# A transformer layer: 13 of 48 weight blocks quantised in another stage, a reordered prologue, and other buffers and banks at the stage ends

### What does this kernel compute?

```python
def attn(x):                       # x is layernorm(x)
    q, k, v = split(x @ w_qkv + b_qkv)              # q and v also get a rank-16 term, times 2
    p = softmax(q @ k.T / 8)
    return (p @ v) @ w_proj + b_proj

def weight_quant(w):               # one scale for a whole matrix
    scale = 1.0 / clip(mean(abs(w)), 1e-5)
    return clip(round(w * scale), -1.0, 1.0) / scale

def act_quant(x):                  # one scale for a token
    scale = 127.0 / clip(max(abs(x), axis=-1), 1e-5)
    return clip(round(x * scale), -128.0, 127.0) / scale

bitlinear = lambda x, w: act_quant(x) @ weight_quant(w).T
x = x + attn(layernorm(x))
h = layernorm(x)
x = x + bitlinear(silu(bitlinear(h, w_gate)) * bitlinear(h, w_up), w_down)
```

### Which lines change?

1. Of the 48 units 35 stay in the attention (windows 14 to 28, at steps 9 and 12, and at step 3 of every third window). For a unit at step 3 the third pass stands at step 8, behind the eviction there. The other 13, all of `w_down`, are quantised in the first gate-and-up stage of s = 0 (11) and in the projections behind it (2): the scaling by ScalarE, the two other passes by VectorE, with loads, buffers and stores of their own.
2. Prologue of s = 0: the weights of v are loaded as two halves, the first one ahead of the other weights. The v matmuls of the first half of the channels run one tile behind the transposes, those of the second half seven; before, both ran six behind. The first fold uses PSUM bank 2 in place of 6.
3. The last down stages: the transposes of the quantised h stand right behind the chunk they follow, instead of one chunk later; two more of them use banks 4 and 5; where banks come free late, the chunk begins with k = 2 and 3.
4. The layernorm of s = 1 has four input buffers in place of two, with loads and statistics one or two tiles further ahead.
5. The projection hands over to the feed-forward part after 20 half tiles in place of 21, and the stores of the attention's result are issued two bias additions behind.

```diff
-TERN_W0 = 14
-TERN_AT = [16 * w + t for w in range(TERN_W0, 30) for t in (4, 9, 12)]
-PJ_FIRST = 29 * 16 + 6
-NPJ = 21
+TERN_W0, NA = 14, 35
+TERN_AT = [16 * w + t for w in range(TERN_W0, 29) for t in ((3, 9, 12) if w % 3 == 0 else (9, 12))]
+HOST_AT = (1, 5, 7, 11, 13, 17, 19, 23, 25, 27, 29)
+HOST_PJ = (23, 27)
+RELOAD_AT = (0, 4, 10, 16)
+NH = len(HOST_AT) + len(HOST_PJ)
+PJ_FIRST = 29 * 16 + 8
+NPJ = 20
-LAG = 6
+LAG = (1, 7)
...
+    def h_load(e, x):
+        if x < NH:
+            if x >= 2:
+                e.wait_ge(*at("wtn", NA + x - 2, 1))
+            landed(e.dma_start(out=wsh[:, x % 2, :], in_=WF[NA + x]), f"wsh{x % 2}", x)
...
                 for j in range(2):
+                    v_load(e, s, j)
                     t_load(e, j)
                     landed(e.dma_start(out=wqk[:, j, 1, :], in_=WK[j]), f"wk{j}", s, j)
                     if j == 0:
-                        v_load(e, s)
+                        e.wait_ge(*at("xs3", s, 3))
...
+                    if s == 0 and g == 0 and n in HOST_AT:
+                        h_scale(e, HOST_AT.index(n))
...
+    def h_scale(e, x):
+        e.wait_ge(*at(f"wsh{x % 2}", x))
+        if x == 0:
+            e.wait_ge(*at("wmean", "r"))
+        mark(e.activation(wsh[:, x % 2, :], wsh[:, x % 2, :], AF.Identity, scale=cl(c_wr + 2), bias=cl(c_mag)),
+             "wha", x)
...
                     if s == 0 and n in TERN_AT:
-                        wtern(TERN_AT.index(n))
+                        wtern(TERN_AT.index(n), False)
+
+                    if s == 0 and (n - 5 if kt == 8 else n) in TERN_AT and kt != 3:
+                        wtern(TERN_AT.index(n - 5 if kt == 8 else n), True)
...
+                    if s == 0 and g == 0 and n in HOST_AT:
+                        h_tern(e, HOST_AT.index(n))
...
+    def h_tern(e, x):
+        i = NA + x
+        e.wait_ge(*at("wha", x))
+        if x >= 1:
+            e.wait_ge(*at("wtn", i - 1))
+        mark(e.tensor_scalar(wth[:], wsh[:, x % 2, :], MAGIC, 1.0, ALU.subtract, ALU.min), "wtn", i, 1)
+        if x >= 2:
+            e.wait_ge(*at(f"th{x % 2}", x - 2))
+        e.wait_ge(*at("wtn", i, 1))
+        mark(e.tensor_scalar(wqh[:, x % 2, :], wth[:], -1.0, None, ALU.max, saturate=False), "wtn", i)
...
             for m_ in range(16):
                 d_chunk(e, s, NG - 2, m_)
-                if m_ > 0:
-                    h_t(e, s, NG - 1, 2 * m_ - 2)
-                    h_t(e, s, NG - 1, 2 * m_ - 1)
-            h_t(e, s, NG - 1, 30)
-            h_t(e, s, NG - 1, 31)
+                h_t(e, s, NG - 1, 2 * m_)
+                h_t(e, s, NG - 1, 2 * m_ + 1)
...
-        for k in range(GT):
+        late = (m_ == 8 and g == NG - 2) or (m_ == 0 and g == NG - 1)
+        for k in (2, 3, 0, 1) if late else range(GT):
```

More of the change, by code:

```diff
@@ L49 @@
 NWS, NWQ = 4, 3
-TERN_W0 = 14
+TERN_W0, NA = 14, 35
 SUM_AT = [16 * w + t for w in range(14) for t in ((4, 9, 11, 13) if w % 2 == 0 else (4, 9, 12))][:NU]
-TERN_AT = [16 * w + t for w in range(TERN_W0, 30) for t in (4, 9, 12)]
-assert len(SUM_AT) == len(TERN_AT) == NU
-PJ_FIRST = 29 * 16 + 6
-NPJ = 21
+TERN_AT = [16 * w + t for w in range(TERN_W0, 29) for t in ((3, 9, 12) if w % 3 == 0 else (9, 12))]
+assert len(SUM_AT) == NU and len(TERN_AT) == NA
+HOST_AT = (1, 5, 7, 11, 13, 17, 19, 23, 25, 27, 29)
+HOST_PJ = (23, 27)
+RELOAD_AT = (0, 4, 10, 16)
+NH = len(HOST_AT) + len(HOST_PJ)
+assert NA + NH == NU
+PJ_FIRST = 29 * 16 + 8
+NPJ = 20
 XT_UNIT = 28
@@ L140, in build_once @@
     xd = sb("xd", [128, 2, GT, 512], F32, J1)
-    xs = [sb("xs0", [128, 5, C], F32, B), sb("xs1", [128, 2, C], F32, J2)]
+    xs = [sb("xs0", [128, 5, C], F32, B), sb("xs1", [128, 2, C], F32, J2),
+          sb("xs2", [128, 2, C], F32, E)]
     xn = sb("xn", [128, 2, C], BF16, J2 + 8192)
     xis = sb("xis", [128, GT, C], BF16, J2)
+    wsh = sb("wsh", [128, 2, 2048], F32, A + 40960)
+    wqh = sb("wqh", [128, 2, 2048], F8, A + 57344)
+    wth = sb("wth", [128, 2048], BF16, A + 61440)
     wtmp = sb("wtmp", [128, 2048], BF16, J2)
@@ L264, in sp @@
                     gate_up(e, s, 0, k - 1)
+            if s == 0:
+                h_load(e, 0)
+                h_load(e, 1)
             for ti in range(2 * GT, KT - 2):
@@ L272, in sp @@
                     x_rows(e, s, KT - 1)
[L273 to L278, removed]
+                for n in range(32):
+                    if g + 1 < NG and n in RELOAD_AT:
+                        reload(e, s, g + 1, RELOAD_AT.index(n))
+                    if n % 4 == 3 and n // 4 + 2 < FW:
+                        gate_up(e, s, g, n // 4 + 2)
+                    if s == 0 and g == 0 and n in HOST_AT:
+                        h_load(e, HOST_AT.index(n) + 2)
                 if g > 0:
@@ L288, in sp @@
                 e.wait_ge(*at("gu", s, NG - 1, 31))
-                landed(e.dma_start(out=bvb[:], in_=BVB), "bvb_in", s + 1)
                 e.wait_ge(*at("xtr", s, KT - 1))
                 e.wait_ge(*at("xi", s, KT - 1))
-                x_load(e, s + 1, 0)
-                x_load(e, s + 1, 1)
+                for i in range(4):
+                    x_load(e, s + 1, i)
+                landed(e.dma_start(out=bvb[:], in_=BVB), "bvb_in", s + 1)
             for m in range(16):
                 down(e, s, NG - 1, m)
-                if s + 1 < BL and m >= 2:
+                if s + 1 < BL and m >= 4:
                     x_load(e, s + 1, m)
@@ L313, in x_load, with x_slot @@
             e.wait_ge(*at("xn", s, i - n))
-        landed(e.dma_start(out=xs[s][:, i % n, :], in_=X[s * N + i * 128:s * N + (i + 1) * 128, :]),
+        landed(e.dma_start(out=x_slot(s, i), in_=X[s * N + i * 128:s * N + (i + 1) * 128, :]),
                f"xs{i % n}", s, i)
     def x_slots(s):
-        return 5 if s == 0 else 2
+        return 5 if s == 0 else 4
+    def x_slot(s, i):
+        x = i % x_slots(s)
+        if s == 0:
+            return xs[0][:, x, :]
+        return xs[2][:, x, :] if x < 2 else xs[1][:, x - 2, :]
     def f_load(e, kind, j):
@@ L348, in gate_up @@
             if s == 0:
-                for i in range(NU - NWQ, NU):
+                for i in range(NA - NWQ, NA):
                     e.wait_ge(*at(f"tq{i % NWQ}", i))
@@ L377, in down @@
         if g == 0 and m == 0:
+            if s == 0:
+                e.wait_ge(*at(f"th{(NH - 2) % 2}", NH - 2))
+                e.wait_ge(*at(f"th{(NH - 1) % 2}", NH - 1))
             e.wait_ge(*at("pj", s, KT - 1, 1))
@@ L429, in pool @@
                             t_store(e, i - NU)
-                if w // 4 == NP - 1:
-                    g = w % 4
-                    for k in range(GT):
[L434 to L442, removed]
+                if w == NWIN - 4:
+                    for ti in range(NPJ // 2):
+                        bias_add(e, s, ti)
+                        x2_store(e, s, ti - 1)
+            x2_store(e, s, NPJ // 2 - 1)
+            bias_add(e, s, NPJ // 2)
+            bias_add(e, s, NPJ // 2 + 1)
+            if s == 0:
+                for x in range(len(HOST_AT)):
+                    h_store(e, x)
+            for ti in range(NPJ // 2, KT):
+                x2_store(e, s, ti)
+                if ti + 2 < KT:
+                    bias_add(e, s, ti + 2)
+            if s == 0:
+                for x in range(len(HOST_AT), NH):
+                    h_store(e, x)
             for g in range(NG):
@@ L450, in pool @@
                 if g == 1 and s + 1 < BL:
-                    v_load(e, s + 1)
+                    v_load(e, s + 1, 0)
+                    v_load(e, s + 1, 1)
     def t_load(e, j):
@@ L460, in t_store, with h_store @@
         landed(e.dma_start(out=tern_dst(i), in_=wtq[i % NWQ][:]), f"tq{i % NWQ}", i)
+    def h_store(e, x):
+        e.wait_ge(*at("wtn", NA + x))
+        landed(e.dma_start(out=tern_dst(NA + x), in_=wqh[:, x % 2, :]), f"th{x % 2}", x)
     def q_store(e, j):
@@ L464, in q_store, with v_load @@
         landed(e.dma_start(out=SQ[j], in_=wqk[:, j % 2, 0, :]), f"sq{j % 2}", j)
-    def v_load(e, s):
-        landed(e.dma_start(out=wv[:].rearrange("p a b -> p (a b)"), in_=WV), "wv_in", s)
+    def v_load(e, s, h):
+        landed(e.dma_start(out=wv[:, :, h * 512:(h + 1) * 512], in_=WV[:, :, h * 512:(h + 1) * 512]),
+               f"wv{h}", s)
     def bias_add(e, s, ti):
@@ L517, in act @@
                         xt_copy(e, s, 0, GT - 1, 4)
+                    if s == 0 and g == 0 and n in HOST_AT:
+                        h_scale(e, HOST_AT.index(n))
+                if s == 0 and g == 0:
+                    for x in range(len(HOST_AT), NH):
+                        h_scale(e, x)
             for b in range(32):
@@ L596, in dve, with vevict @@
         for s in range(BL):
-            def vevict(i):
-                for h in range(2):
+            def vevict(i, halves=(0, 1)):
+                for h in halves:
                     hs_ = slice(h * 512, (h + 1) * 512)
@@ L612, in fold @@
             def fold(j):
```

(56 more changed lines are left out.)

32 lines of the change are left out of this document (13 added, 19 removed).

### What did one profiled run look like?

The page is one execution under the profiler, slowest core; times in us unless marked ns, Lnnn a source line. Parts: engine busy times, 40 slices in busy tenths (PEclk is TensorE's granted clock), DMA queues, the critical chain, the costliest instruction groups (busy, mean ns, idle before and its releaser), DMA issues.

```text
span 2942.0 us, 46091 instructions; the slowest of 8 cores (2931.5 to 2942.0 us)
## 1 busy us (share of the span) xinstructions
PE 2766.8 (94%) x15810; PEld 1147.0 (39%) x15957; DVE 1640.9 (56%) x2444; ACT 1520.3 (52%) x1780; POOL 176.8 (6%) x176
## 2 busy tenths in 40 slices
PE   4999988888999999999989999999999999999998
PEld 2433322222344444444444333333334444444443
DVE  5577778778665836535454233333366573662541
ACT  2388876766532524313320888888853252341330
POOL 0000011112301000000000000000040100000000
PEclk9999999999999999999999999999999999999999
DMA  7387766655723242342352000000063324232223
GB/s 194 113 249 233 235 214 203 208 179 178 195 97 122 83 147 86 109 129 86 119 190 58 14 9 8 8 8 1 30 194 100 115 94 136 86 115 94 101 94 108
DMA packets 93790, 348.85 MB, mean 119 GB/s; under 512 B 10112, under 2 KB 10112, under 8 KB 78720
## 3 DMA queue, kind: packets, MB, share of 16 engines
q1 hardware_dynamic: 74944, 282.44, 29.9%
q0 software_dynamic: 18624, 63.45, 7.5%
HBM read 308.10 MB, written 50.33 MB: 122 GB/s over the span
## 4 chain that ended last, share of the span: by engine, by line
PE 78%; DVE 9%; issue 7%; DMA 4%; ACT 1%; DVEq 0%; POOL 0%; SPq 0%; ACTq 0%; POOLq 0%
PE ps_all L1077 28%; PE ps_all L1202 14%; PE ps_all L1016 8%; PE ps_all L994 7%; PE ps_all L930 7%; PE ps_all L999 6%; PE ps_all L923 3%; PE ps_all L1141 3%; DVE dsb L668 2%; PE ps_all L1177 2%; DMA xs<-x 2%; DVE wst L688 1%; DVE wtmp L690 1%; DVE dsb L662 1%; DVE qk L609 1%
## 5 line engine op out<-in xcount | busy, mean ns | idle before, releaser
L491 ACT ACTIVATE exps<-ps_all 128x1024 bf16<-128x1024 f32 x1024 | 1004.8, 1021 | 332.7 <-PE ps_all L1016 328.6
L1077 PE MATMUL ps_all<-gus,xi_fm 128*128 128x512 fp8e4 x4096 | 917.9, 379 | 3.2 <-DVE hbuf L753 3.2
L510 ACT ACTIVATE silu<-ps_all,col 128x512 f32<-128x512 f32 x256 | 175.9, 687 | 773.7 <-PE ps_all L1077 773.4
L1077 PEld LDWEIGHTS ps_all<-gus,xi_fm 128*128 128x128 bf16 x4096 | 391.5, 98 | 443.5 <-issue 7.1
L1202 PE MATMUL ps_all<-ds,hi_fm 128*128 128x512 fp8e4 x2048 | 453.5, 381 | 7.4 <-DMA ds<-s_d 3.8
L1016 PE MATMUL ps_all<-qk 64*128 64x512 bf16 x2048 | 402.1, 389 | 7.9 <-ACT exps L491 4.6
L994 PE MATMUL ps_all<-exps,v_tm 128*64 128x512 bf16 x2048 | 408.3, 395 | 0.0
L999 PE MATMUL ps_all<-exps,oneb 128*64 128x512 bf16 x2048 | 395.9, 383 | 0.8 <-DVE dsb L662 0.8
L930 PE MATMUL ps_all<-xn_fm,wqk 128*128 128x512 bf16 x909 | 275.1, 389 | 54.5 <-DVE qk L609 35.8
L1202 PEld LDWEIGHTS ps_all<-ds,hi_fm 128*128 128x128 bf16 x2048 | 198.8, 98 | 241.1 <-issue 13.4
L1016 PEld LDWEIGHTS ps_all<-qk 64*128 64x128 bf16 x2048 | 99.0, 93 | 430.8 <-issue 428.9
(11 more groups left out here) (93 smaller groups left out, 1691.8 us busy)
## 6 DMA issues: line engine op xcount, KB each, us to landing
wst<-w_ffn SPq DMA_DIRECT2D x96, 1024.0 KB, 7.4
gus<-s_g SPq DMA_DIRECT2D x64, 512.0 KB, 3.7
gus<-s_u SPq DMA_DIRECT2D x64, 512.0 KB, 4.6
ds<-s_d SPq DMA_DIRECT2D x128, 256.0 KB, 2.9
xs<-x SPq DMA_DIRECT2D x32, 512.0 KB, 5.5
xr<-x SPq DMA_DIRECT2D x32, 512.0 KB, 5.3
s_x<-xr POOLq DMA_DIRECT2D x32, 512.0 KB, 5.0
rl<-s_x SPq DMA_DIRECT2D x32, 512.0 KB, 4.8
```

What stands on the lines that cost most here:

```text
L491: mark(e.activation(exps[:, n % 4, :, :], PS[:, 2 * (n % 2):2 * (n % 2) + 2, :], AF.Exp, scale=ASCALE), "ex", s, n)
L510: mark(e.activation(silu[:, n % 2, :], PS[:, 2 * (n % 2), :], AF.Silu, scale=cl(c_gs + (g % 2) * GT + k)), "si", s, g, n)
L1077: m = e.matmul(PS[:, 2 * (n % 2) + u, :], xi_fm[:, g % 2, cc, k * 128:(k + 1) * 128], gus[:, fw % 2, u, cc * 512:(cc + 1) * 512], start=cc ...
```

### How fast was the old version?

| what | value |
|---|---|
| median of 3 runs (lowest, highest) | 3090.79 us (2946.05, 3262.96) |
| the profiled execution: time, span | 2943.57 us, 2942.0 us |
| TensorE busy | 2766.8 us (94%) |
| VectorE busy | 1640.9 us (56%) |
| ScalarE busy | 1520.3 us (52%) |
| mean granted TensorE clock, this core | 0.991 |
| chain of work that ended last | TensorE 78%, VectorE 9%, issue 7%, DMA 4%, ScalarE 1% |
| TensorE's waits for the q and k evictions (L609), by waiting line | 35.8 us (L930), 12.4 us (L984), 9.7 us (L980) |
| the middle one of the three quantising passes (L690), mean | 1269 ns |

### What was predicted before the run?

TensorE was taken to bound nearly every stage, with VectorE holding it up where the change acts. The terms summed as 2943.6 - 40 - 8 - 6 + 5 = 2895 us, with a range of 2868 to 2938 us.

### Did it help?

The kernel now needs 1.6% less time.

The changed kernel takes 2899.91 us (median), the kernel before 2946.42 us (median of ten runs, where the table above has three). The ratio is 0.9841, with a 95% interval of 0.9829 to 0.9853: 1.6% faster. Both medians count all runs, while ratios and readings leave out executions, or the cores of a die, that ran at a lower clock and took longer (up to 3276.84 us).

The account below looks back on a forecast made before the run.

Parts of the forecast that it names:

- Step 1: Attention of the first sequence: quantising costs about 65 us; fewer eviction waits and a recovered clock save 40 us.
- most units out of the way: Attention of the first sequence: most units leave from ahead of step 8; part of the 40 us saving.
- 13 fewer: Attention of the first sequence: 13 of 48 units leave altogether; part of the same 40 us saving.
- The forecast's rival: Units at steps 9 and 12 delay step 0's eviction; hosted units cost TensorE 2 to 3 us each; near 2960 us.
- Step 2: Prologue, 20 to 40 us: work on v starting at tile 1 fills part of TensorE's idle time, saving 8 us.
- Step 3: Down stages at the end of the sequence: better order and buffers save some 6 us over both sequences.
- Step 4: Gate-and-up stage: the added VectorE and ScalarE passes for 11 units fit; late products cost 5 us.

### Why the prediction held

The forecast was 2895 us in a range of 2868 to 2938 us, within 2% as the likeliest; measured were 2899.91 us, 1.6% less than before. The main cause is in the attention of the first sequence, which fell from 676.0 to 629.1 us: ten of its windows no longer have any quantising work in VectorE's queue between the normalisation and the eviction at step 8, for which TensorE waits. These ten alone went from 209.0 to 174.6 us. (The last of them has no such eviction; it gave only 1.2 us.)

**Step 1: quantising costs 65 us and 40 of them go, by fewer waits for the evictions at step 8 and a recovered clock.** Right in mechanism, too small in size: 46.9 us. With the quantising put back as it was, and all else changed, the attention took 674.9 us. The 65 us were well read: the sixteen windows that quantised took 66.6 us longer than the same windows of the second sequence (350.9 against 284.3 us), and after the change 19.9 us longer (301.0 against 281.1 us). The waits for q and k evictions between 400 and 740 us fell from 40.7 to 15.8 us, to 39% and not to a quarter as forecast, and the granted clock rose from 0.95 to 0.99, where 1.00 is 2.4 GHz and half of it the lower level. What the clock adds can be read from two neighbouring windows before (core 7), with the same three units each; the granted clock is the third number from the end:

```profile
499.40:519.80 20.40, 17.42 (x114) 5.39 (x112) 17.05 (x16) 15.63 (x17) 3.84 (x5) 1.00 0.56 182
519.80:542.40 22.60, 19.62 (x116) 5.80 (x114) 17.76 (x16) 15.48 (x16) 2.71 (x3) 0.85 0.81 257
```

The first took 20.4 us at 1.00, the second 2.2 us more at 0.85, for the same matmuls. Each has one wait of 2.98 us for an eviction. So where the clock falls behind such a wait, the window loses more than the wait; why it fell in the second and not in the first these runs do not show. The Trainium skill ("TensorE: Matmul & The Clock Gate", section "What's actually happening") says that the share of clock pulses let through is set by how busy TensorE has recently been; the trace agrees for the kernels before and after, the one with more idle time having the lower clock (busy for 206.9 of 240 us at 0.95, and for 224.2 at 0.99, core 7), but it is no rule from case to case, as the last section shows.

The forecast took "most units out of the way" and "13 fewer" as one thing and did not ask which of them it was. The answer is: each is worth little alone. The order with all 48 units gave 9.8 us of attention, 13 units fewer with a whole one still ahead of step 8 gave 8.0 us, both together 45.8 us. Two deadlines explain this. In an undelayed window of 17.3 us the normalisation leaves VectorE idle for only 0.17 us before the eviction of step 8 is due, and the rest of the window takes two units (three passes of 1.28, 1.23 and 1.23 us each) with 0.19 us to spare. The first deadline: a whole unit ahead of step 8 misses it whatever the mean load. With VectorE busy for 168 of 240 us TensorE waited as long as with 196 us (32.9 and 35.7 us). A split one misses it by its two passes: put back into the ten windows it cost 13.8 us. Nothing ahead of it meets it. The second deadline is the eviction at step 0: with all 48 units and one split in each window, its third pass and two whole units come between the two evictions, and TensorE waited twice in most windows, 1.65 us at step 8 and 0.80 us at step 0. 48 units over 16 windows are three in each, and the rows show no room for a third (0.19 us are left, a unit takes 3.7 us; three behind step 8 were not run). 35 over 15 windows let ten windows do with two. So the smaller number is what lets the order work.

The forecast's rival, that the pair of units behind step 8 would delay the eviction at step 0 so that the waits only move, did not come about in the windows of two units, with 0.19 us to spare. It did in part where three are left: those windows took 18.6 to 22.4 us in place of 17.3 us, most with a wait at both ends.

The Trainium skill ("VectorE: DVE Perf Modes", section "The perf-mode tier table") gives 1227 ns for a tensor_scalar of 2048 f32 values and 693 ns for bf16 ones. The trace agrees on the first (1227 ns for the second pass after the change). The third pass reads bf16 and writes fp8 and took 1225 ns (mean of 35), so in this kernel it costs as much as an f32 pass.

**Not in the forecast by itself: window 29.** It held the last three units and the first projections together and took 33.0 us; now it has no unit and takes 23.2 us. The other start of the projections is not what shortened it: with that start and the three units put back it took 35.5 us. From window 29 to the first gate-and-up product the time fell from 93.5 to 85.7 us, and with the quantising put back it was 93.8 us. These 7.8 us, beside 39.2 us of windows 14 to 28, are about what step 1 fell short by. No later stage hung on the last unit: it was quantised 68 us before the gate-and-up stage began, and not just before it, and is now 89 us before it.

**Step 2: 8 us in the prologue.** Right in kind, 5.1 us in size. TensorE was busy for 7.80 us from 20 to 40 us in place of 2.88 us, and that difference of 4.9 us is close to the gain. With the old order of prologue and v weights put back into the changed kernel, the first exponential came at 126.9 us in place of 118.4 us and the kernel took 2909.09 us; that form starts 3.4 us later than the kernel before, so the 5.1 us size the term. The start stayed bound by the arrival of data: TensorE's first long wait was 16.8 us for the first normalised tile and is now 16.5 us for the first half of the v weights, with the DMA engines at 0.99 and above in both.

**Step 3: 6 us from the down stages.** 4.6 us between the second gate-and-up stage and the second sequence's attention, 0.4 us at the end of the kernel, where one projection more is done behind the attention than before (some 1.9 us, by the first such stage with nothing hosted, 136.7 against 134.8 us). In the 160 us of the first sequence's last down stages TensorE stood for 7.9 us on core 7, against 9.3 us on that core before and 11.8 us on core 4, from which the forecast was read. Right within what the cores differ by. The parts (order of the transposes, banks, input buffers) were not run one by one, so which of them gave the 5 us is not shown.

**Step 4: 5 us for hosting 13 units.** Undersized: the stage went from 134.8 to 144.2 us, and 136.7 us with nothing hosted, so the hosting costs 7.5 us, 0.6 us for each unit and not the 2 to 3 us of the forecast's rival. The stage was also shorter than the 200 us over which the forecast spread the work. TensorE's waits for the product on VectorE in that stage went from 1.5 to 6.0 us. The price is small beside what it makes possible, since VectorE was busy for only 25 of 40 us there and is now for 34.

The sum came out near because two terms that were too small for the gain (46.9 for 40) and for the cost (9.4 for 5) and one too large (5.1 for 8) nearly cancel.

### What carries over to other kernels?

Where a busy engine serves both filler work and a small operation that the bounding engine waits for, count the time between the deadlines and not the mean load: filler that fits in the gap costs nothing (17.3 us a window with two units or none), and a unit moved ahead of the deadline lengthens the window by 3 to 5 us. Moving work elsewhere and reordering it can each look useless when tried alone (8.0 and 9.8 us) and be worth far more together (45.8 us), because the first makes the room that the second needs. If an item must stand ahead of a deadline, cutting off its last third is worth something: half of the loss with two units in a window (205.5 to 188.4 us over ten windows, of 30.9 us in all), less with three (208.0 to 199.8 us), where the cut third runs into the next deadline.

### What did the runs show of the hardware that was not expected?

Waits of TensorE of no more than 3.3 us each, one or two to a window, went with a lower granted clock in part of the windows: the 22.6 us at 0.85 shown above. How long and how many they must be for it is not settled by these runs. From 400 to 640 us (core 7) the clock was 0.95 in the kernel before (13 eviction waits, the longest 3.3 us), 0.96 with 35 units and a whole one ahead of step 8 in each window (12, 3.0 us), 0.96 with 35 units and a split one in each window (15, 2.3 us), 0.95 with 35 units, nothing split and a whole one ahead in every third window (5, 3.0 us), but 0.99 with 48 units and one split in each window (23, 2.2 us) and 0.99 after the change (11, 2.3 us).
